# A fused graph layer, attention and expert layer: the scores' two inner products become one, and four engines' orders of work are changed

## The chip, the cores and the metric

The kernel runs on one core of a Trainium2 chip. The metric is the device time of one execution in microseconds (us), the median of several. Before the change it is 1489.41 us (three runs, 1488.57 to 1491.38).

## The reference

The input is 128 graphs ("batches") of 128 nodes ("tokens") with 128 features, and a 128x128 adjacency matrix for each graph. Everything is float32. For each graph the reference computes

```
ln1 = layernorm(x)
agg = (adj + eps*I) @ ln1                      # graph layer
h   = silu(rmsnorm(agg @ W1 + b1) * w)         # 512 wide
x1  = x + h @ W2 + b2
ln2 = layernorm(x1)                            # attention and expert layer starts from ln2
hn  = rmsnorm(ln2)
q, k, v = hn @ wq, hn @ wk, hn @ wv            # 4 heads of q, 2 of k and v, 32 wide
q = q*cos + rotate_half(q)*sin                 # the same for k
att = softmax(causal(q @ k.T / sqrt(32)))
x2  = ln2 + (att @ v) @ wo
flat = rmsnorm(x2);  p = softmax(flat @ router)
out  = x1 + x2 + sum over the 2 best of 8 experts of gate * expert(flat)
```

An expert is `(silu(flat@w1) * (flat@w3)) @ w2` with 341 hidden columns.

## The kernel before, in words

There are two stages. The first takes the graphs in 32 groups of four, so that a group is 4 x 128 = 512 columns, and ends by scattering each token's row (with its gates) into a list for its expert in HBM. The second takes 272 tiles of 128 rows from these lists and runs the experts. The change touches only the first stage.

The first stage is a software pipeline of four steps A to D over the groups, and Z ahead of them. In turn i, Z handles group i+1 (load, statistics and first layer norm), A group i (the graph layer up to x1), B group i-1 (norms, q, k, v, rotary products, scores), C group i-2 (softmax, attention, output projection, x2, the choice of experts) and D group i-3 (gates, rows, scatter). Each engine has its own list of steps, written out by hand, in `pipelined(engine, [("C", step), ...])`; in every turn it walks through that list in order, and each step waits on semaphores for what it reads and for what it overwrites. An engine does nothing out of order, so a step that waits holds up all steps behind it. Turns 4 to 30 are one hardware loop; the turns before and after are unrolled. Buffers are single: a tile of the next group overwrites that of this one.

PSUM has eight banks of 512 columns: `pa[0..2]` serve the graph layer, the mean squares, the row sums and the output projection, `pb[0]` values, attention and ranks, `pb[1..4]` serve in turn hn transposed and the keys (`pb[1]`), the two rotary q products (`pb[3]`, `pb[4]`), the scores of the four heads, and the probabilities transposed.

What the change and the prediction touch, by engine, with lines of the kernel before:

- TensorE (PE), in the order of a turn: `aggregate`, the transposes of the probabilities (L1136), `hn_turn` (hn transposed, L1100), `attend` (L1155), `rsum_turn` (L1165), `mean_square` (L1053), `keys` (L1105), `queries_values` (L1110, L1117), `project` (L1042), `spread` (the inverse norm as columns, L1063), `hidden_1` (two of the graph layer's four hidden chunks, L1074; the second waits until x2 and the logits have left its bank), `scores` (four bfloat16 mask products, L1123, then 32 products, L1128: for each graph and head the q*cos part and then the rotated q*sin part against k, accumulated in PSUM; each float32 product is two passes, so 64 records), `ranks` (L1184, waits for `choose`), `hidden_2` (the other two chunks, L1079, each into a bank that VectorE must have emptied), `gnn_out` (two bias products, L1084, then, once all four silus are done, 16 products, L1089).
- VectorE (DVE): `probsT_out` copies the transposed probabilities of heads 0 to 2 out of PSUM (L820), `norm_2` makes hn (L777), `ms_out` the mean square (L716), `ropes_k` (L785, then kT in two instructions, L791, both operands in SBUF), `gates` (five small instructions, L863 to L873), `ropes_q` (the two rotary q products, L798), `x2_out` (L764 to L769), `scale_hid` (one instruction for each hidden chunk, L725), `choose` (the best experts, L844 to L856), `maxes` (row maxima of the scores, L807), `ranked` (L880 to L889), `x1_out` (x1 and its statistics, L739 to L756).
- ScalarE (ACT): `exps` (the softmax's exponentials, L545), the copy of head 3 (L560), `v_out` (L537), `rrms_out` (L520), `norm_1` (ln1, L513), `x2_squares` (L586), `ln2_out` (ln2 as hn times a ratio, L573), `silus` (L525).
- GpSimd (POOL): `rstd_2` (L417), `rrms_2`, `tokens_step`, `sums_out` (x1 + x2, 512 columns, L386), `rrms_1` (L402), `rstd_1` (L391 to L397), `ratio_2` (L423 to L428), `add_epsilon` (adj + eps*I, 512 columns, L381), `ln_logits_out` (L435), `scatter` (eight indirect DMAs, L462).

Of the kernel before, what the change touches and what calls it, by code (L numbers as in the profile page):

```python
# [63 lines left out]
def gnn_attention_moe(nc, t):  # L64
    ctx = ExitStack()
    with ctx:
# [78 lines left out]
        ratio_parts = sb("ratio_parts", [128, 2, PER_GROUP])  # L145
        ratio2 = sb("ratio2", [128, PER_GROUP])
        ln2 = sb("ln2", [128, PER_GROUP, DIM])
# [213 lines left out]
        def _(pool):  # L361
# [93 lines left out]
            def scatter(d):  # L455
# [4 lines left out]
                for k in range(CHOICES):  # L460
                    for n in range(PER_GROUP):
# [4 lines left out]
            pipelined(pool, [("D", tokens_step), ("D", sums_out), ("A", rrms_1), ("Z", rstd_1),  # L466
                             ("B", ratio_2), ("Z", add_epsilon), ("B", ln_logits_out), ("D", scatter), ("A", rstd_2),
# [24 lines left out]
        def _(act):  # L492
# [29 lines left out]
            def silus(a):  # L522
                for c in range(GNN_CHUNKS):
                    act.wait_ge(S("scaled_done"), 4 * a + c + 1)
                    act.activation(hid[:, c, :], hid[:, c, :], ACT.Silu, scale=rmsw[:, c:c + 1]  # L525
                                   ).then_inc(S("silu_done"), 1)

# [40 lines left out]
            def ln2_out(b):  # L568
                act.wait_ge(S("ratio2_done"), b + 1)
                act.wait_ge(S("hn_done"), b + 1)  # L570
                act.wait_ge(S("x2_done"), b)
                for n in range(PER_GROUP):
                    last = act.activation(ln2[:, n, :], hn[:, n, :], ACT.Copy, scale=ratio2[:, n:n + 1])  # L573
# [22 lines left out]
            def numerators(d):  # L596
# [5 lines left out]
                            ("D", numerators), ("D", flat_out), ("C", rsumT_out), ("B", v_out), ("A", rrms_out), ("Z", norm_1), ("C", x2_squares), ("B", ln2_out),  # L602
                            ("A", silus)], once={1: other_weights})
# [37 lines left out]
        def _(dve):  # L641
# [85 lines left out]

            def scale_hid_1(a):
                scale_hid(a, 0, 2)
# [4 lines left out]
            def x1_out(a):  # L734

                for half in range(2):
                    x1 = x1_of(a, half * COLS // 2, (half + 1) * COLS // 2)
                    dve.wait_ge(S("gnn_psum"), 2 * a + half + 1)
                    dve.tensor_tensor(x1, pa[half][:, 0:COLS // 2], x1, ALU.add).then_inc(S("x1_done"), 1)  # L739
                    dve.wait_ge(S("x1_done"), 2 * a + half + 1)  # L740

                    dve.sem_inc(S("x1_seen"), 1)
                    for n in range(2 * half, 2 * half + 2):
                        last = dve.bn_stats(stats2[:, n, :], x1_of(a, n * DIM, (n + 1) * DIM))
                last.then_inc(S("stats2_done"), 1)
                dve.wait_ge(S("stats2_done"), a + 1)
                dve.sem_inc(S("stats2_seen"), 1)
# [5 lines left out]
                dve.wait_ge(S("ratio_parts_done"), a)  # L753
# [18 lines left out]
            def norm_2(b):  # L772
                dve.wait_ge(S("rstd2_done"), b + 1)
                dve.wait_ge(S("hnT_psum"), b)
                dve.wait_ge(S("ln2_done"), b)
# [26 lines left out]

            def maxes(b, heads):
# [6 lines left out]
            def maxes_1(b):  # L810
                maxes(b, range(2))

            def maxes_2(b):
                maxes(b, range(2, HEADS))
# [10 lines left out]
            def probsT_out_2(c):  # L825
# [4 lines left out]
                probsT_out(c, range(2, HEADS - 1))  # L830
# [62 lines left out]
            def slots(d):  # L893
# [105 lines left out]
        def _(pe):  # L999
# [94 lines left out]
            def hn_turn(b, c):  # L1094
                pe.wait_ge(S("hn_done"), b + 1)
                if c is not None:

                    pe.wait_ge(S("pT_done"), 3 * c + 1)
# [254 lines left out]
```

## Time and profile before

The profiled execution took 1486.98 us, its span was 1485.2 us.

| what | before |
|---|---|
| median of three runs | 1489.41 us |
| profiled execution, its span | 1486.98 us, 1485.2 us |
| PE, DVE, ACT, POOL busy over the span | 91%, 63%, 72%, 67% |
| start of one turn's products L1089 to the next one's | 411.07 to 437.04 us |
| first tile of the second stage | about 885 us |

The page of the profile gives busy shares of the whole span. The timeline and the chain of waits give single instructions by their start; a turn is best followed from one start of the graph layer's last products (L1089) to the next, because the turns of the loop repeat each other. PEld is the weight load of TensorE.

### The profile page before, as it was taken

To read this page: it belongs to the slowest core of one execution; us is meant where nothing else is said; L and a number is where in the kernel's file an instruction comes from. 1 tells how busy PE (TensorE), PEld (TensorE's weight loads), DVE (VectorE), ACT (ScalarE), POOL (GpSimd) and SP (SyncE) were. 2 spreads that over 40 slices of the span, in tenths; PEclk is the share of its full clock that TensorE was granted. 3 is DMA by queue.
4 is the path that set the end of the run, shared out by engine and by line. 5 is a ranking of instruction groups with operands and counts; after the bars stand their busy time and mean duration, and the time that the engine had idled before them with its cause. 6 is when DMAs were issued, how large, how long until landed. Compare 5 with 4: busy or idle time off the path is not lost.

```text
span 1485.2 us, 45871 instructions
## 1 busy us (share of the span) xinstructions
PE 1356.8 (91%) x12330; PEld 1119.8 (75%) x12363; DVE 931.7 (63%) x3184; ACT 1074.3 (72%) x2929; POOL 994.4 (67%) x1084
## 2 busy tenths in 40 slices
PE   6999899989989998998999739999999999999997
PEld 4666666666666666666666529999999999999996
DVE  4778787887878788787878734444444444444443
ACT  2687878788787878878787727777777677777774
POOL 2357666676766667676666556777777677776776
PEclk9999999999999999999999959999999999999998
DMA  2711111111111111111110124444444544444443
GB/s 97 242 39 60 47 43 64 43 59 43 60 46 44 63 43 61 43 59 45 45 62 29 36 72 61 64 61 61 64 61 61 74 63 61 63 63 61 62 64 38
DMA packets 124755, 90.13 MB, mean 61 GB/s; under 512 B 17328, under 2 KB 111664, under 8 KB 124464
## 3 DMA queue, kind: packets, MB, share of 16 engines
q0 software_dynamic: 47360, 35.16, 17.2%
q1 hardware_dynamic: 76496, 53.36, 12.3%
q10 hardware_dynamic: 864, 1.19, 0.2%
q8 instruction: 15, 0.25, 0.1%
q14 instruction: 20, 0.16, 0.0%
HBM read 41.88 MB, written 47.78 MB: 60 GB/s over the span
## 4 chain that ended last, share of the span: by engine, by line
PE 67%; DVE 14%; issue 10%; POOL 3%; ACT 3%; DVEq 1%; DMA 1%; SPq 1%; POOLq 0%; ACTq 0%
PE pb L1214 12%; PE pb L1219 11%; PE pa L1089 8%; PE pb L1227 6%; PE pa L1227 6%; PE pb L1128 4%; PE pa L1079 4%; PE pa L1074 2%; PE pb L1155 2%; PE pb L1105 2%; PE pa L1236 2%; PE pa L1053 2%; PE pb L1123 2%; ACT hid L525 2%; DVE hid L725 2%
## 5 line engine op out<-in xcount | busy, mean ns | idle before, releaser
L480 POOL DMA_INDIRECT out<-rope_q,token x272 | 423.5, 1557 | 169.4 <-issue 129.2
L618 ACT ACTIVATE hid<-w13e,attention_pack 128x768 f32 x272 | 254.5, 936 | 143.5 <-issue 134.4
L966 DVE TENSOR_TENSOR probsT<-pb,probsT 128x384 f32<-128x384 f32 x272 | 151.7, 558 | 284.5 <-ACT probsT L633 274.4
L462 POOL DMA_INDIRECT sorted<-rows,slot x256 | 249.4, 974 | 92.6 <-issue 88.0
L1214 PE MATMUL pb<-tokT,hid 128*128 128x128 f32 x1632 | 230.7, 278 | 1.4 <-ACT tokT L625 1.1
L1219 PE MATMUL pb<-tokT,hid 128*128 128x128 f32 x1632 | 227.3, 276 | 0.0
L1214 PEld LDWEIGHTS pb<-tokT,hid 128*128 128x128 f32 x1632 | 204.5, 192 | 6.8 <-issue 4.1
L1219 PEld LDWEIGHTS pb<-tokT,hid 128*128 128x128 f32 x1632 | 204.7, 193 | 0.0
L545 ACT ACTIVATE probs<-pb,neg_max 128x128 f32<-128x128 f32 x512 | 182.7, 407 | 0.7 <-DVE neg_max L807 0.3
L1089 PE MATMUL pa<-gnn_pack,hid 128*128 128x128 f32 x1024 | 122.8, 278 | 15.4 <-ACT hid L525 15.4
L1089 PEld LDWEIGHTS pa<-gnn_pack,hid 128*128 128x128 f32 x1024 | 116.7, 192 | 21.5 <-ACT hid L525 21.5
L633 ACT ACTIVATE probsT<-pb 128x384 f32<-128x384 f32 x272 | 128.3, 472 | 2.0 <-PE pb L1214 2.0
L545 ACT ACTIVATION_READ_ACCUMULATOR probs<-pb,neg_max 128x1 f32 x512 | 125.8, 246 | 0.0
L1227 PE MATMUL pb<-w2e,probsT 128*128 x816 | 113.4, 275 | 0.6 <-issue 0.6
L1227 PE MATMUL pa<-w2e,probsT 128*128 x816 | 113.4, 275 | 0.1
L725 DVE SCALAR_TENSOR_TENSOR hid<-pa,early_pack,rrms_cols 128x512 f32<-128x512 f32 x128 | 95.6, 748 | 26.4 <-PE pa L1074 20.7
L417 POOL TENSOR_TENSOR rstd<-var,minus_half 128x4 f32<-128x4 f32 x32 | 33.3, 1039 | 115.9 <-DVE var L754 115.9
L1227 PEld LDWEIGHTS pb<-w2e,probsT 128*128 128x128 f32 x816 | 101.8, 192 | 0.8 <-issue 0.8
L1227 PEld LDWEIGHTS pa<-w2e,probsT 128*128 128x128 f32 x816 | 101.8, 192 | 0.3 <-issue 0.3
L807 DVE TENSOR_REDUCE neg_max<-pb 128x4 f32<-128x512 f32 x128 | 82.0, 683 | 30.1 <-PE pb L1128 30.1
L537 ACT COPY v<-pb 128x288 f32<-128x288 f32 x32 | 12.8, 399 | 118.0 <-PE pb L1117 118.0
L1136 PEld LDWEIGHTS pb<-early_pack,probs 128*128 128x128 f32 x512 | 56.7, 143 | 45.3 <-ACT probs L545 45.3
(197 smaller groups left out, 2773.3 us busy)
## 6 DMA issues: line engine op xcount, KB each, us to landing
probs<-sorted SPq DMA_DIRECT2D x272, 66.0 KB, 2.0
xs<-in_x SPq DMA_DIRECT2D x32, 256.0 KB
adj_in<-in_adj SPq DMA_DIRECT2D x32, 256.0 KB
out<-xs SPq DMA_DIRECT2D x32, 256.0 KB
out<-rope_q,token POOLq DMA_INDIRECT x272, 3.3
sorted<-rows,slot POOLq DMA_INDIRECT x256, 2.3
w13e<-in_w13e SPq DMA_DIRECT2D x1, 3072.0 KB, 12.4
out<-zero_rows SPq DMA_DIRECT2D x1, 2048.0 KB
```

The lines of the kernel that those rows point to most:

```text
L462: pool.indirect_dma_start(t["sorted"][:], bass.IndirectOffsetOnAxis(ap=slot[:, n, k:k + 1], axis=0), rows[:, n, :], None).then_inc(scatter ...
L480: pool.indirect_dma_start(t["out"][:], bass.IndirectOffsetOnAxis(ap=token[:, u:u + 1], axis=0), expert_out[:, u, :], None, compute_op=ALU. ...
L545: last = act.activation(probs[:, h, n * 128:(n + 1) * 128], pb[1 + h][:, n * 128:(n + 1) * 128], ACT.Exp, bias=neg_max[:, h, n:n + 1], acc ...
L618: act.activation(w13[:, u % 2, :], w13e[:, bass.ds(expert, 1), :].rearrange("p e n -> p (e n)"), ACT.Copy, scale=norm2[:, 0:1]).then_inc(S ...
L633: act.activation(act_g[:, u % 2, :], pb[u % 2][:, 0:HID_WIDE], ACT.Silu).then_inc(S("g_done"), 1)
L725: dve.scalar_tensor_tensor(hid[:, c, :], pa[c % 2][:], b1g[:, c:c + 1], rrms_cols[:], ALU.add, ALU.mult).then_inc(S("scaled_done"), 1)
L807: dve.tensor_reduce(neg_max[:, h, :], pb[1 + h][:].rearrange("p (b s) -> p b s", b=4), X_AXIS, ALU.max, negate=True).then_inc(S("max_done" ...
L966: dve.tensor_tensor(hhT[:, u % 2, :], pb[2 + u % 2][:, 0:HID_WIDE], act_g[:, u % 2, :], ALU.mult).then_inc(S("hh_done"), 1)
L1089: last = pe.matmul(pa[n // 2][:, cols(n % 2)], hid[:, c, cols(n)], w2g[:, c, :], start=False, stop=(n % 2 == 1 and c == GNN_CHUNKS - 1))
L1214: last = pe.matmul(pb[u % 2][:, cols(c)], w13[:, u % 2, cols(c)], tokT[:, u % 2, :], start=True, stop=True)
L1219: last = pe.matmul(pb[2 + u % 2][:, cols(c)], w13[:, u % 2, cols(HID_CHUNKS + c)], tokT[:, u % 2, :], start=True, stop=True)
L1227: last = pe.matmul((pb[4], pa[2])[u % 2][:, 0:DIM], hhT[:, u % 2, cols(c)], w2e[:, bass.ds(e, 1), c, :].rearrange("p e n -> p (e n)"), sta ...
```

## The change

TensorE: `scores` is split into `masks` (the mask products) and `scores`, which now does one product for each graph and head, on the sum of the two rotary q parts: 16 products in place of 32. The order becomes `hidden_1`, `masks`, `hidden_2`, `ranks`, `scores`, `gnn_out`. VectorE: a new step `q_sum` adds the two parts, both in SBUF, between the scalings of hidden chunks 0 and 1; `gates` moves ahead of `ms_out`, `ranked` ahead of `maxes`, the maxima are taken three and one, with the fourth between the halves of `x1_out`; the copy of head 2 leaves VectorE. ScalarE: it copies heads 2 and 3; `ln2_out` computes ln2 from x1 by a scale and a bias and moves to step C, between `rsumT_out` and `norm_1`; `v_out` and `rrms_out` follow `norm_1`; `x2_squares` stands between the second and the third silu. GpSimd: `rstd_1`, then `rrms_1`, `add_epsilon` and `ratio_2` with two small instructions more.

```
-                pool.tensor_tensor(ratio_parts[:, 1, :], var2[:, 1, :], rstd2[:], ALU.mult)
-                pool.tensor_tensor(ratio_parts[:, 0, :], var2[:, 0, :], minus_half[:], ALU.pow
-                                   ).then_inc(S("ratio_parts_done"), 1)
-                pool.wait_ge(S("ratio_parts_done"), b + 1)
                 pool.wait_ge(S("ln2_done"), b)
-                pool.tensor_tensor(ratio2[:], ratio_parts[:, 0, :], ratio_parts[:, 1, :], ALU.mult
-                                   ).then_inc(S("ratio2_done"), 1)
+                pool.tensor_tensor(var_rstd2[:], var2[:, 1, :], rstd2[:], ALU.mult)
+                pool.tensor_tensor(minus_mean2[:], zeros[:], mv2[:, :, 0], ALU.subtract)
+                pool.tensor_tensor(ln_rstd2[:], var2[:, 0, :], minus_half[:], ALU.pow).then_inc(S("ln_rstd2_done"), 1)
+                pool.wait_ge(S("ln_rstd2_done"), b + 1)
+                pool.tensor_tensor(ln_shift2[:], minus_mean2[:], ln_rstd2[:], ALU.mult)
+                pool.tensor_tensor(ratio2[:], ln_rstd2[:], var_rstd2[:], ALU.mult).then_inc(S("ratio2_done"), 1)
...
-            pipelined(pool, [("D", tokens_step), ("D", sums_out), ("A", rrms_1), ("Z", rstd_1),
-                             ("B", ratio_2), ("Z", add_epsilon), ("B", ln_logits_out), ("D", scatter), ("A", rstd_2),
+            pipelined(pool, [("D", tokens_step), ("D", sums_out), ("Z", rstd_1), ("A", rrms_1),
+                             ("Z", add_epsilon), ("B", ratio_2), ("B", ln_logits_out), ("D", scatter), ("A", rstd_2),
                              ("C", rrms_2)],
...
-                act.wait_ge(S("pT_psum"), 4 * c + 4)
                 act.wait_ge(S("y_psum"), c)
-                act.copy(probsT[:, HEADS - 1, :], pb[HEADS][:]).then_inc(S("pT_last_done"), 1)
+                for h in range(2, HEADS):
+                    act.wait_ge(S("pT_psum"), 4 * c + h + 1)
+                    act.copy(probsT[:, h, :], pb[1 + h][:]).then_inc(S("pT_last_done"), 1)
...
+            def ln2_out(c):
+                act.wait_ge(S("ratio2_done"), c + 1)
+                act.wait_ge(S("x2_done"), c)
+                for n in range(PER_GROUP):
+                    last = act.activation(ln2[:, n, :], x1_of(c, n * DIM, (n + 1) * DIM), ACT.Identity,
+                                          scale=ln_rstd2[:, n:n + 1], bias=ln_shift2[:, n:n + 1])
                 last.then_inc(S("ln2_done"), 1)
...
-                            ("D", numerators), ("D", flat_out), ("C", rsumT_out), ("B", v_out), ("A", rrms_out), ("Z", norm_1), ("C", x2_squares), ("B", ln2_out),
-                            ("A", silus)], once={1: other_weights})
+                            ("D", numerators), ("D", flat_out), ("C", rsumT_out), ("C", ln2_out), ("Z", norm_1), ("B", v_out), ("A", rrms_out),
+                            ("A", silus_1), ("C", x2_squares), ("A", silus_2)], once={1: other_weights})
...
+            def stats_2(a):
                 dve.wait_ge(S("stats2_done"), a + 1)
+                dve.wait_ge(S("ratio2_done"), a)
...
+            def q_sum(b):
+                dve.wait_ge(S("qk_done"), 2 * b + 2)
+                dve.tensor_tensor(rope_q[:, 0, :], rope_q[:, 0, :], rope_q[:, 1, :], ALU.add
+                                  ).then_inc(S("q_summed"), 1)
...
-            pipelined(dve, [("C", probsT_out_1), ("B", norm_2), ("C", probsT_out_2), ("A", gram_product),
-                            ("Z", stats_1), ("D", slots), ("A", ms_out), ("C", yT_out), ("B", ropes_k), ("D", gates),
-                            ("B", ropes_q), ("C", x2_out), ("A", scale_hid_1), ("C", choose),
-                            ("B", maxes_1), ("A", scale_hid_2), ("B", maxes_2), ("C", ranked), ("A", x1_out)],
+            pipelined(dve, [("C", probsT_out_1), ("B", norm_2), ("C", sums_inverse), ("A", gram_product),
+                            ("Z", stats_1), ("D", slots), ("D", gates), ("A", ms_out), ("C", yT_out), ("B", ropes_k),
+                            ("B", ropes_q), ("C", x2_out), ("A", scale_hid_0), ("B", q_sum), ("A", scale_hid_1), ("C", choose),
+                            ("A", scale_hid_2), ("C", ranked), ("B", maxes_1), ("A", x1_first), ("B", maxes_2),
+                            ("A", x1_second), ("A", stats_2)],
...
-            def scores(b):
+            def masks(b):
                 pe.wait_ge(S("qk_done"), 2 * b + 2)
                 for h in range(HEADS):
                     pe.matmul(pb[1 + h][:], ident_bf[:], mask_rows[:], start=True, stop=False)
-                for n in range(PER_GROUP):
-                    for r in range(2):
-                        for h in range(HEADS):
-                            part = slice(32 * h, 32 * h + 32)
-                            last = pe.matmul(pb[1 + h][:, cols(n)], rope_q[part, r, cols(n)], kT[part, cols(n)],
-                                             start=False, stop=(n == 3 and r == 1))
+
+            def scores(b):
+                pe.wait_ge(S("q_summed"), b + 1)
+                for n in range(PER_GROUP):
+                    for h in range(HEADS):
+                        part = slice(32 * h, 32 * h + 32)
+                        last = pe.matmul(pb[1 + h][:, cols(n)], rope_q[part, 0, cols(n)], kT[part, cols(n)], start=False,
+                                         stop=(n == 3))
                 last.then_inc(S("s_psum"), 1)
...
-                           ("Ab", spread), ("Ac", hidden_1), ("B", scores), ("Cab", ranks), ("A", hidden_2),
+                           ("Ab", spread), ("Ac", hidden_1), ("B", masks), ("A", hidden_2), ("Cab", ranks), ("B", scores),
                            ("A", gnn_out)], once={0: gram_weights, 1: other_weights})
```

## Rows read from the trace of the kernel before

**Rows 1.** The page's first line.

```profile
span 1485.2 us, 45871 instructions
```

**Rows 2.** Stretch, its length, busy PE PEld DVE ACT POOL, PE clock, DMA share, GB/s.

```profile
94.00:800.00 706.00, 641.45 (x6105) 449.00 (x6128) 554.98 (x1959) 550.38 (x1793) 484.30 (x680) 1.00 0.16 51
```

**Rows 3.** Chain of waits, one turn: start, us, engine, tile, line.

```profile
411.07 3.85 PE pa L1089 x32
...
420.36 0.27 issue
...
429.20 1.12 PE pa L1074 x2
...
431.19 2.00 PE pb L1128 x64
...
433.62 1.83 PE pa L1079 x4
...
437.04 3.85 PE pa L1089 x32
```

**Rows 4.** Timeline, PE, first hidden chunk: start, us, engine, line, operands [idle before].

```profile
427.86 1.02 PE L1074 MATMUL pa<-agg,gnn_pack 128*128 128x512 f32 x2
```

**Rows 5.** Timeline of the same turn, DVE.

```profile
421.89 0.38 DVE L704 BATCH_NORM_AGGREGATE mv<-stats 128x2 f32<-128x6 f32 x4 [0.18 <-DVE stats L698]
...
424.81 1.39 DVE L791 TENSOR_TENSOR kT<-rope_k 64x512 f32<-64x512 f32 x2
...
427.03 1.29 DVE L798 TENSOR_TENSOR rope_q<-pb,attention_pack 128x512 f32<-128x512 f32 x2
...
428.99 0.15 DVE L769 TENSOR_TENSOR logits<-pa,ln_logits 128x8 f32<-128x8 f32 x1
429.06 0.74 DVE L725 SCALAR_TENSOR_TENSOR hid<-pa,early_pack,rrms_cols 128x512 f32<-128x512 f32 x1
...
431.03 0.36 DVE L844 MAX8 sorted<-logits 128x8 f32<-128x8 f32 x4
...
432.21 0.22 DVE L856 TENSOR_TENSOR chosen<-routing_pack,order 128x64 bf16<-128x64 f32 x1
```

**Rows 6.** Timeline of the same turn, POOL.

```profile
420.57 1.29 POOL L386 TENSOR_TENSOR xs<-xs,x 128x512 f32 x1
...
423.48 1.02 POOL L402 TENSOR_TENSOR rrms<-ms,minus_half 128x4 f32<-128x4 f32 x1 [1.61 <-DVE ms L716]
...
424.91 1.46 POOL L395 TENSOR_TENSOR rstd<-var,minus_half 128x4 f32<-128x4 f32 x1
...
428.08 1.27 POOL L381 TENSOR_TENSOR adj_eps<-adj_in,eps_ident 128x512 f32<-128x512 f32 x1
```

**Rows 7.** Timeline of the same turn, ACT.

```profile
419.27 0.59 ACT L560 COPY probsT<-pb 128x512 f32<-128x512 f32 x1 [0.75 <-PE pb L1136]
...
426.65 0.40 ACT L537 COPY v<-pb 128x288 f32<-128x288 f32 x1 [3.73 <-PE pb L1117]
...
430.09 0.30 ACT L586 ACTIVATE x_sq<-x 128x128 f32<-128x128 f32 x1
...
431.69 1.26 ACT L573 ACTIVATE ln<-hn,ratio 128x128 f32<-128x128 f32 x4
...
432.97 1.28 ACT L525 ACT_TABLE_LOAD   x1
...
434.26 2.73 ACT L525 ACTIVATE hid<-hid,gnn_pack 128x512 f32<-128x512 f32 x4
```

**Rows 8.** Timeline at the second stage's first tile, PE and ACT.

```profile
886.18 1.62 PE L1214 MATMUL pb<-tokT,hid 128*128 128x128 f32 x6 [0.63 <-ACT tokT L625]
...
887.18 1.28 ACT L633 ACT_TABLE_LOAD   x1
```

**Rows 9.** Timeline of a later, unrolled turn: POOL, then DVE.

```profile
809.85 1.28 POOL L386 TENSOR_TENSOR xs<-xs,x 128x512 f32<-128x512 f32 x1
...
810.03 1.12 DVE L897 CAST slot<-slot_f 128x8 int32<-128x8 f32 x1
```

More of the change, by code:

```diff
@@ L144, in gnn_attention_moe @@
         rstd2 = sb("rstd2", [128, PER_GROUP])
-        ratio_parts = sb("ratio_parts", [128, 2, PER_GROUP])
+        var_rstd2 = sb("var_rstd2", [128, PER_GROUP])
         ratio2 = sb("ratio2", [128, PER_GROUP])
+        ln_rstd2 = sb("ln_rstd2", [128, PER_GROUP])
+        minus_mean2 = sb("minus_mean2", [128, PER_GROUP])
+        ln_shift2 = sb("ln_shift2", [128, PER_GROUP])
         ln2 = sb("ln2", [128, PER_GROUP, DIM])
@@ L520, in rrms_out, with silus @@
                 act.copy(rrms_cols[:], pb[0][:]).then_inc(S("rrms_cols_done"), 1)
-            def silus(a):
-                for c in range(GNN_CHUNKS):
+            def silus(a, chunks):
+                for c in chunks:
                     act.wait_ge(S("scaled_done"), 4 * a + c + 1)
@@ L526, in silus, with silus_1, silus_2 @@
                                    ).then_inc(S("silu_done"), 1)
+            def silus_1(a):
+                silus(a, range(2))
+            def silus_2(a):
+                silus(a, range(2, GNN_CHUNKS))
             def hnT_out(b):
@@ L566, in rsum_widen @@
                          ).then_inc(S("rsum_wide_done"), 1)
[L568 to L571, printed above, removed]
+            def ln2_out(c):
+                act.wait_ge(S("ratio2_done"), c + 1)
+                act.wait_ge(S("x2_done"), c)
                 for n in range(PER_GROUP):
-                    last = act.activation(ln2[:, n, :], hn[:, n, :], ACT.Copy, scale=ratio2[:, n:n + 1])
+                    last = act.activation(ln2[:, n, :], x1_of(c, n * DIM, (n + 1) * DIM), ACT.Identity,
+                                          scale=ln_rstd2[:, n:n + 1], bias=ln_shift2[:, n:n + 1])
                 last.then_inc(S("ln2_done"), 1)
@@ L726, in scale_hid, with scale_hid_0, x1_half, x1_first @@
                                              ALU.add, ALU.mult).then_inc(S("scaled_done"), 1)
+            def scale_hid_0(a):
+                scale_hid(a, 0, 1)
             def scale_hid_1(a):
-                scale_hid(a, 0, 2)
+                scale_hid(a, 1, 2)
             def scale_hid_2(a):
                 scale_hid(a, 2, 4)
[L734 to L745, printed above, removed]
+            def x1_half(a, half):
+                x1 = x1_of(a, half * COLS // 2, (half + 1) * COLS // 2)
+                dve.wait_ge(S("gnn_psum"), 2 * a + half + 1)
+                dve.tensor_tensor(x1, pa[half][:, 0:COLS // 2], x1, ALU.add).then_inc(S("x1_done"), 1)
+                dve.wait_ge(S("x1_done"), 2 * a + half + 1)
+                dve.sem_inc(S("x1_seen"), 1)
+                for n in range(2 * half, 2 * half + 2):
+                    last = dve.bn_stats(stats2[:, n, :], x1_of(a, n * DIM, (n + 1) * DIM))
+                return last
+            def x1_first(a):
+                x1_half(a, 0)
+            def x1_second(a):
+                x1_half(a, 1).then_inc(S("stats2_done"), 1)
+            def stats_2(a):
                 dve.wait_ge(S("stats2_done"), a + 1)
+                dve.wait_ge(S("ratio2_done"), a)
                 dve.sem_inc(S("stats2_seen"), 1)
@@ L774, in norm_2 @@
                 dve.wait_ge(S("hnT_psum"), b)
-                dve.wait_ge(S("ln2_done"), b)
                 for n in range(PER_GROUP):
@@ L810, in maxes_1 @@
             def maxes_1(b):
-                maxes(b, range(2))
+                maxes(b, range(3))
             def maxes_2(b):
-                maxes(b, range(2, HEADS))
+                maxes(b, range(3, HEADS))
             def probsT_out(c, heads):
@@ L823, in probsT_out_1, with sums_inverse @@
                 probsT_out(c, range(2))
-            def probsT_out_2(c):
+            def sums_inverse(c):
                 dve.wait_ge(S("probs_done"), 4 * c + 4)
@@ L829, in probsT_out_2 @@
                 dve.reciprocal(rsum[:], prob_sums[:]).then_inc(S("rsum_done"), 1)
-                probsT_out(c, range(2, HEADS - 1))
             def yT_out(c):
@@ L1096, in hn_turn @@
                 if c is not None:
-                    pe.wait_ge(S("pT_done"), 3 * c + 1)
+                    pe.wait_ge(S("pT_done"), 2 * c + 1)
                 for n in range(PER_GROUP):
@@ L1145, in attend @@
             def attend(c, a):
-                pe.wait_ge(S("pT_done"), 3 * c + 3)
-                pe.wait_ge(S("pT_last_done"), c + 1)
+                pe.wait_ge(S("pT_done"), 2 * c + 2)
+                pe.wait_ge(S("pT_last_done"), 2 * c + 2)
                 pe.wait_ge(S("v_done"), c + 1)
```

1 line of the change is left out of this document (removed).

## The prediction

> **What bounds the kernel now.** I read the page first, then the busy time by stretch, then the chain of waits and the timelines of one turn. In the stretch 94 to 800 us TensorE is busy 641 of 706 us at the full granted clock (2.4 GHz), and no other engine comes near that [rows 2]. So the first stage is close to TensorE's work, and what can be won is work taken off TensorE or time in which it stands still. The second stage is not touched, and I leave its time as it is.
>
> The chain of waits shows one turn as the distance between two starts of the graph layer's last products: 437.04 - 411.07 = 25.97 us [rows 3]. All clock times below are those of this turn, and the new turn's length is the new time of the second start less 411.07. The reader is to see three things in it. The scores take 2.00 us, ahead of hidden_2 with 1.83 us, and only after both do the last scalings, silus and the products follow. TensorE stands 0.27 us between hn's transposes and `attend`. And it stands before the second half of hidden_1: that starts at 429.20, when the logits are out of its bank (428.99 + 0.15 = 429.14 [rows 5]), while the first half ended at 427.86 + 1.02 = 428.88 [rows 4].
>
> **The change part by part, up to `attend`.** VectorE loses one copy of 512 columns, ScalarE gets it. ScalarE stood 0.75 us before its own copy and that one takes 0.59 [rows 7], so the new copy fits in front of it and moves nothing. `attend` no longer waits for VectorE's last copy. Bounds: between 0 and the whole 0.27 us of idle [rows 3]; I take 0.2, since the waits themselves still have to be read. Everything on TensorE up to the first half of hidden_1 is work without a gap and moves by the same 0.2: it ends at 428.68.
>
> **From the keys to x2.** `gates` lies now between kT (end 424.81 + 1.39 = 426.20) and the rotary q (427.03): 0.83 us [rows 5]. In its new place it stands before `ms_out`; POOL's mean-square power waited 1.61 us for that [rows 6], and a copy is gone from the same stretch, so it costs nothing there. If that cover were gone, `rrms_1` would be late by up to 0.83, and its reader `spread` stands behind keys, queries, values and projection on TensorE. By this alone the logits end at 429.14 - 0.2 - 0.83 = 428.1, ahead of the first half's end, and hidden_1 runs through.
>
> But GpSimd's new order brings `add_epsilon` (512 columns, 1.27 us) from 428.08 forward. `sums_out` ends at 420.57 + 1.29 = 421.86 [rows 6]. The next group's means were done at 421.89 + 0.38 = 422.27 [rows 5], and come some 0.6 earlier without the copy (0.59 on ScalarE [rows 7]). Then rstd_1: its power began 0.41 after the step before it (424.91 against 423.48 + 1.02); with a power of 1.02 as `rrms_1` shows and 0.2 for the shift, an estimate, it ends at 423.5. `rrms_1` ends at 424.5, and `add_epsilon` would run from 424.5 to 425.8. kT, two instructions with both operands in SBUF, would run from 424.6 to 426.0: the two meet. Today kT meets only the short power of rstd_1, which is 1.46 us long there against 1.02 for the same form elsewhere [rows 6], so the two engines do hold each other up. How VectorE fares against a long GpSimd operation is seen in a later turn: a cast of eight columns lasted 1.12 us and ended at 811.15, when `sums_out`, begun before it, had ended at 811.13 [rows 9]. I take the same here: kT loses 1.27 us. Bounds: 0 (GpSimd waits for both halves of kT) and 1.27 (it goes first, or in between). Then kT ends at 424.5 + 1.27 + 1.39 = 427.2, rotary q 1.29 later at 428.45, and the logits after 429.14 - 428.32 = 0.82 more, at 429.3. The first scaling, 0.08 ahead of the logits' end today, starts at 429.25, 0.2 later than today: the gain from `gates` is eaten.
>
> The Trainium skill's "SBUF — State Buffer", section "SBUF: two separate sides", says that VectorE and GpSimd share a pair of ports as an exclusive lock: an operation of VectorE with two SBUF inputs and one of GpSimd that reads SBUF don't share it, and whichever starts second is fully blocked. By that rule the 1.27 us are lost whichever way the two fall unless both halves of kT go first; the cast above agrees, and no run here shows kT itself blocked.
>
> **ScalarE up to the silus.** `ln2_out` moves into the 3.73 us for which ScalarE stands before `v_out` [rows 7]. Its four instructions take 1.26 today; with a bias as well I take 1.6, an estimate, and as much for `norm_1`, which also moves there: 3.2 us, 0.5 less than the cover, or 0.3 as the values come 0.2 earlier. If the cover were short, `v_out` and then `spread` would be late by the rest. The 1.26 us of `ln2_out` ahead of the silus go.
>
> **From the first scaling to the products.** Today this takes 437.04 - 429.06 = 7.98 us. New, VectorE: scaling 0.74; q_sum, which the trace does not show, 0.69 as half of kT's 1.39 (bounds 0.64, half of rotary q, and 1.96, the same behind a GpSimd operation of 1.27); scaling 0.74; `choose` from 431.03 to 432.21 + 0.22, 1.40; two scalings 1.48; then the last silu 2.73 / 4 = 0.68 and 0.1 for hand-offs: 5.83 us, so the products start at 429.25 + 5.83 = 435.1. `ranked` and the maxima come behind that, beside the products, where VectorE waits today.
>
> ScalarE: second scaling done at 429.25 + 2.17 = 431.42, second silu 432.1, squares 431.69 - 430.09 = 1.60 to 433.7, two silus 435.1. This needs the silu's table load (1.28 us) to be over by then. It is issued ahead of the wait: at the second stage's first tile the load starts at 887.18 while the products its silu waits for run until 886.18 + 1.62 = 887.80 [rows 8]. So it starts once `rrms_out` has ended, a good us ahead.
>
> TensorE: second half of hidden_1 and masks 431.19 - 429.20 = 1.99 us from 429.35, hidden_2 1.83, ranks 433.62 - 433.19 = 0.43, scores on one part instead of two 1.00 (bounds 1.00 and 2.00): 434.6, then two short bias products of under 0.3 each, 435.1 at most. The three engines come out together, so 435.1 it is, and 1.0 us more or less on one of them would not be won in full.
>
> **The sum.** New turn 435.1 - 411.07 = 24.03 us, 1.94 less than 25.97. From the products to hn's transposes nothing changes: the fourth maximum fills VectorE's wait for the second half of x1. The 32 groups give 31 turns with both A and B, and the last turns lose what q_sum and the late scores cost without an A; I count 30. 30 x 1.94 = 58 us. The profiled execution took 1486.98 us (1.8 beside its span [rows 1]), so 1429; it was 2.4 below the median of the runs, and for the median I say 1489.4 - 58 = 1431 us, own range 1422 to 1441.
>
> **Rivals.** (a) GpSimd loses against kT, or arrives later than I reckon. Then the first scaling waits for the first half of hidden_1, 428.68 + 0.07 = 428.75, the products start at 434.6, a turn is won 2.45 us, and the time is 1489.4 - 74 = 1416. For it: the two starts are 0.1 apart by sums of estimates. Against: any overlap is enough.
> (b) The table load stands behind the wait for the first scaling. Then it ends at 429.99 + 1.28 = 431.27, and two silus, squares and two silus (1.36 + 1.60 + 1.36) end at 435.6: 1.44 a turn, 1446. Against it: rows 8.
> (c) Slower: `x2_squares` stands now between silus. All squares of the trace run under the exponentials' table; if the silu's table lacks them, each turn loads twice more, on ScalarE's chain and with no slack. 2 x 1.28 moves the products to 437.7, 0.6 later than today: 1489.4 + 19 = 1508. It decides from two loads on; one would still be 0.7 faster. Against it: copies and identities run under both tables today, and squares are as simple.
> The Trainium skill's "ScalarE: Activation LUTs", "What ACT_TABLE_LOAD costs", gives 2.66 us for every switch, 1283 ns and a drain; the silus begin 0.01 us after their load of 1.28 (432.97, 434.26 [rows 7]), so the trace shows no drain. With 2.66 each, (c) would come out at some 1590.
>
> **How the numbers follow.** Forecast 0.50, (a) 0.25, (b) 0.13, (c) 0.05; 0.07 remain for a wait that I overlook and that gives back most of the gain, half of it faster. The range 1412 to 1454 holds forecast, (a) and (b). Runs of this kernel lie within 0.2% of each other, which I take as what can be told from no change. Faster by more 0.91, within 0.03, slower 0.06.
>
> **What would show it.** A turn of 24.0 us; 32 records of L1128's kind in 1.0 us; kT lasting 2.6 us over its two instructions, beside `add_epsilon` (forecast), or 1.4 (a); the silu's table load starting before the first scaling has ended, or after (b); two table loads a turn, or four (c); `attend` 0.2 us after hn's transposes less than today. The forecast is wrong if the turn is above 24.6 or below 23.7 us.

## The result, and the profile after

The changed kernel takes 1414.25 us (median of 4 runs, 1413.65 to 1417.66) beside 1489.3 us for the kernel before, timed with it: a ratio of 0.950 (95% interval 0.949 to 0.951). Its profiled execution took 1414.34 us. The page's first line, beside [rows 1]:

```profile
span 1412.5 us, 43941 instructions
```

TensorE's busy time in the repeating turns (stretch, its length, busy PE, PEld, DVE, ACT, POOL, PE clock, DMA share, GB/s), beside [rows 2]:

```profile
94.00:740.00 646.00, 609.65 (x5285) 432.94 (x5281) 582.02 (x1969) 575.69 (x1850) 511.13 (x738) 1.00 0.17 56
```

TensorE was busy 91% of its stretch before and is 94% now; VectorE went from 79 to 90%, ScalarE from 78 to 89%. The engines have moved closer together, and this is what the experiments turn on.

The chain of waits over one turn (start, us, engine, tile, line), beside [rows 3]. L1113 is the graph layer's last products, L1124 hn's transposes, L810 kT, L735 the scalings, L824 the new sum, L596 the squares, L528 the silus:

```profile
378.45 2.07 PE pa L1113 x16
...
387.14 0.65 PE pb L1124 x4
...
391.90 0.06 DVE kT L810
...
392.60 0.33 DVE kT L810
393.02 1.28 issue
394.30 1.29 DVE rope_q L817 x2
...
396.33 0.74 DVE hid L735
397.08 0.60 DVE rope_q L824
397.67 0.72 DVE hid L735
...
399.05 0.40 ACT x_sq L596 x2
...
401.25 0.71 ACT hid L528
402.01 1.05 PE pa L1113 x7
```

The turn is 402.01 - 378.45 = 23.56 us, 2.41 less than the 25.97 of before. Before, the chain ran through TensorE from the logits to the products; now it runs through VectorE from the keys to the second scaling and then through ScalarE, and comes back to TensorE only at the products. Over the run the products' starts give 28 turns that together are 66.3 us shorter, 1.6 us ahead of them, 2.4 in the last turn and 2.4 between that and the second stage: 72.7 us, the whole difference of the two spans. The second stage takes what it took.

The rows of the same turn, VectorE first, beside [rows 5]:

```profile
391.90 2.37 DVE L810 TENSOR_TENSOR kT<-rope_k 64x512 f32<-64x512 f32 x2
...
396.33 0.74 DVE L735 SCALAR_TENSOR_TENSOR hid<-pa,early_pack,rrms_cols 128x512 f32<-128x512 f32 x1
396.99 0.69 DVE L824 TENSOR_TENSOR rope_q<-rope_q 128x512 f32<-128x512 f32 x1
397.64 0.75 DVE L735 SCALAR_TENSOR_TENSOR hid<-pa,early_pack,rrms_cols 128x512 f32<-128x512 f32 x1
...
399.63 1.40 DVE L735 SCALAR_TENSOR_TENSOR hid<-pa,early_pack,rrms_cols 128x512 f32<-128x512 f32 x2
```

GpSimd, beside [rows 6]:

```profile
391.96 1.76 POOL L384 TENSOR_TENSOR adj_eps<-adj_in,eps_ident 128x512 f32<-128x512 f32 x1
```

ScalarE, beside [rows 7]:

```profile
395.15 0.59 ACT L523 COPY rrms_cols<-pb 128x512 f32<-128x512 f32 x1 [1.01 <-PE pb L1087]
395.75 1.28 ACT L528 ACT_TABLE_LOAD   x1
397.11 0.72 ACT L528 ACTIVATE hid<-hid,gnn_pack 128x512 f32<-128x512 f32 x1
398.42 0.72 ACT L528 ACTIVATE hid<-hid,gnn_pack 128x512 f32<-128x512 f32 x1 [0.59 <-DVE hid L735]
...
400.64 1.32 ACT L528 ACTIVATE hid<-hid,gnn_pack 128x512 f32<-128x512 f32 x2
```

TensorE's end of the turn:

```profile
400.44 1.17 PE L1154 MATMUL pb<-kT,rope_q 32*128 32x128 f32 x32
401.55 0.39 PE L1108 MATMUL pa<-b_terms,sum_terms 128*128 128x256 bf16 x2
402.01 2.16 PE L1113 MATMUL pa<-gnn_pack,hid 128*128 128x128 f32 x17
```

The bias products end at 401.94 and the last silu at 401.96, so two engines arrive together. kT and `add_epsilon` met: each is longer than alone, 2.37 us instead of 1.39 and 1.76 instead of 1.27. The silu's table load begins as soon as the copy is out, while its silu waits for a scaling that ends at 397.07.

### The profile page after: what moved, and what is told of

It reads as the page before. It is cut to its first block, busy times and chain, and to the rows that moved or that the text cites. A ratio compares the mean times of both kernels' runs of the same rounds, so it can differ in the third digit from the quotient of the medians.

```text
span 1412.5 us, 43941 instructions
## 1 busy us (share of the span) xinstructions
PE 1319.0 (93%) x11338; PEld 1097.6 (78%) x11339; DVE 957.2 (68%) x3184; ACT 1100.2 (78%) x2961; POOL 1022.0 (72%) x1148
## 4 chain that ended last, share of the span: by engine, by line
PE 55%; DVE 18%; issue 13%; ACT 7%; POOL 4%; DVEq 2%; DMA 1%; ACTq 0%; POOLq 0%; SPq 0%
PE pb L1240 13%; PE pb L1245 12%; PE pb L1253 6%; PE pa L1253 6%; PE pa L1113 5%; DVE hid L735 3%; ACT x_sq L596 3%; DVE rope_q L817 3%; ACT hid L528 2%; PE pb L1129 2%; PE pb L1181 2%; PE pa L1262 2%; PE pa L1077 2%; DVE xs L751 2%; POOL sorted L465 2%
## 5 line engine op out<-in xcount | busy, mean ns | idle before, releaser
L465 POOL DMA_INDIRECT sorted<-rows,slot x256 | 252.6, 987 | 91.6 <-issue 88.4
L1113 PEld LDWEIGHTS pa<-gnn_pack,hid 128*128 128x128 f32 x1024 | 116.7, 192 | 12.1 <-ACT hid L528 12.1
L1113 PE MATMUL pa<-gnn_pack,hid 128*128 128x128 f32 x1024 | 122.8, 278 | 3.2 <-ACT hid L528 0.9
L528 ACT ACTIVATE hid<-hid,gnn_pack 128x512 f32<-128x512 f32 x128 | 88.6, 714 | 25.1 <-DVE hid L735 22.9
L735 DVE SCALAR_TENSOR_TENSOR hid<-pa,early_pack,rrms_cols 128x512 f32<-128x512 f32 x128 | 92.9, 745 | 8.4 <-PE pa L1098 5.7
L635 ACT COPY tokT<-pa 128x128 f32<-128x128 f32 x272 | 72.4, 266 | 24.0 <-PE pa L1262 6.4
L1162 PE MATMUL pb<-early_pack,probs 128*128 128x128 f32 x512 | 77.5, 285 | 11.5 <-ACT probs L554 11.2
```

The costliest lines, as they stand in the source:

```text
L465: pool.indirect_dma_start(t["sorted"][:], bass.IndirectOffsetOnAxis(ap=slot[:, n, k:k + 1], axis=0), rows[:, n, :], None).then_inc(scatter ...
L735: dve.scalar_tensor_tensor(hid[:, c, :], pa[c % 2][:], b1g[:, c:c + 1], rrms_cols[:], ALU.add, ALU.mult).then_inc(S("scaled_done"), 1)
L1113: last = pe.matmul(pa[n // 2][:, cols(n % 2)], hid[:, c, cols(n)], w2g[:, c, :], start=False, stop=(n % 2 == 1 and c == GNN_CHUNKS - 1))
L1162: last = pe.transpose(pb[1 + h][:, cols(n)], probs[:, h, cols(n)], ident[:])
```

## The experiments

The theory from these rows: in the last part of a turn, from the `rrms_cols` copy to the products, three runs of work (instructions on one engine that follow each other almost without a gap) end within tenths of a microsecond of each other, on TensorE, on ScalarE and on VectorE. A part of the change is then worth what it takes off the run that ends last, and only down to the next. The rival is the reading with which the prediction began: TensorE's work bounds the stage, and the parts add up.

All kernels that were timed, with the turn read from the products' starts. The ratio stands against the kernel before, timed alongside each. The diffs below are shortened, and their lines on matmuls tell in words what a loop does.

| kernel | us | ratio, 95% interval | turn, us |
|---|---|---|---|
| before | 1489 | 1 | 25.97 |
| changed | 1414.25 | 0.950 (0.949 to 0.951) | 23.56 |
| e1: changed, `add_epsilon` later | 1405.22 | 0.9445 (0.9429 to 0.9460) | 23.29 |
| e5: e1, sum later | 1404.95 | 0.9437 (0.9422 to 0.9453) | 23.22 |
| e2: changed, without the sum | 1430.45 | 0.9619 (0.9603 to 0.9635) | 24.14 |
| e7: changed, `norm_1` back | 1436.44 | 0.9648 (0.9632 to 0.9664) | 24.34 |
| e4: changed, `gates` back | 1438.98 | 0.9675 (0.9659 to 0.9691) | 24.35 |
| e8: changed, TensorE's order back | 1466.63 | 0.9853 (0.9837 to 0.9870) | 25.23 |
| e3: before with the sum | 1495.26 | 1.0061 (1.0043 to 1.0079) | 25.85, seven of 27.48 |
| e9: before with the sum and both products | 1490.27 | 1.0002 (0.9991 to 1.0013) | 25.97 |
| e10: before with `norm_1` earlier | 1490.05 | 1.0011 (1.0001 to 1.0020) | 25.97 |
| e11: before with the sum and `norm_1` earlier | 1471.14 | 0.9883 (0.9866 to 0.9899) | 25.38 |

**Does GpSimd hold kT up?**

```diff
-  ("Z", add_epsilon), ("B", ratio_2), ("B", ln_logits_out),
+  ("B", ratio_2), ("Z", add_epsilon), ("B", ln_logits_out),
```

> The changed kernel with add_epsilon put back behind ratio_2 in GpSimd's order, nothing else. Theory: in the changed kernel add_epsilon (512 columns, both operands in SBUF) and kT hold each other up; kT lasts 2.37 us instead of 1.39 and delays rotary q, x2 and the first scaling. Then here kT takes 1.39 again, add_epsilon 1.27 instead of 1.76, the first scaling waits for the first half of hidden_1 and starts some 0.28 us earlier; 0.28 x 30 turns = 8 us, so about 1406 us. Rival 1: the blocking costs nothing, since the first scaling would wait as long for TensorE: kT 1.39, time 1414. Rival 2: add_epsilon now meets q_sum, which has two SBUF operands too, and blocks it instead: q_sum up to 1.9 us, 1414 to 1435.

It came out at 1405.22 us, 9 below the changed kernel. VectorE's and then GpSimd's rows of its timeline:

```profile
388.26 1.39 DVE L810 TENSOR_TENSOR kT<-rope_k 64x512 f32<-64x512 f32 x2
...
392.48 0.75 DVE L735 SCALAR_TENSOR_TENSOR hid<-pa,early_pack,rrms_cols 128x512 f32<-128x512 f32 x1 [0.49 <-PE pa L1098]
...
391.05 1.27 POOL L384 TENSOR_TENSOR adj_eps<-adj_in,eps_ident 128x512 f32<-128x512 f32 x1
```

With `add_epsilon` behind the short powers, kT and it have their own lengths back. Most of the 0.98 us turns into waits: the first scaling now stands 0.49 us until hidden_1's first half is done. It starts 8.98 us after hn's transposes instead of 9.19, the products 5.63 after it instead of 5.68, and so the turn gains 0.26. The meeting cost the change 8 us by the ratios, 9 by the two times.

**What is the sum worth in the new order?**

```diff
-  ("A", scale_hid_0), ("B", q_sum), ("A", scale_hid_1),
+  ("A", scale_hid_0), ("A", scale_hid_1),
...
-  32 matmuls on rope_q[part, 0]
+  64 matmuls on rope_q[part, 0] and rope_q[part, 1]
```

> The changed kernel with the two products of the scores as before (64 records) and without q_sum; all new orders kept. Theory: TensorE, VectorE and ScalarE come out together at the last products, so the sum is worth most of its 1.0 us on TensorE: the scores start at the same time, last 2.0 instead of 1.0 us and set the turn, 23.55 + 0.9 = 24.4 us, about 1440 us. Rival: the gain is in the new order alone and ScalarE's silus set the turn; without q_sum they come 0.6 earlier: 23.0 us, about 1396.

Measured 1430.45 us, between the two but on the theory's side: the sum is worth 0.58 us a turn. TensorE's rows:

```profile
407.55 2.07 PE L1154 MATMUL pb<-kT,rope_q 32*128 32x128 f32 x64
409.55 0.39 PE L1108 MATMUL pa<-b_terms,sum_terms 128*128 128x256 bf16 x2
409.78 1.39 PE L1113 MATMUL pa<-gnn_pack,hid 128*128 128x128 f32 x11
```

The products follow the bias products directly: TensorE ends last. The scores are 0.90 us longer, and 0.58 of it shows. VectorE's 0.69 us for the sum win nothing by being dropped, since the second scaling then waits for hidden_1.

**The same sum in the kernel before.**

```diff
-  ("C", x2_out), ("A", scale_hid_1), ("C", choose),
+  ("C", x2_out), ("A", scale_hid_0), ("B", q_sum), ("A", scale_hid_1), ("C", choose),
...
-  64 matmuls on rope_q[part, 0] and rope_q[part, 1]
+  wait for q_summed; 32 matmuls on rope_q[part, 0]
```

> The kernel before with only q_sum (between the scalings of chunks 0 and 1) and one product for each graph and head; all orders as before. Theory: the scores lose 1.0 us, but ranks then waits for choose, which q_sum delays, so 0.6 us a turn are won: about 1471 us; the rest of the gain of the change is in the orders. Rival 1: the sum brings most of the change's gain, 1.5 us a turn or more: 1444 or less. Rival 2: q_sum on VectorE costs as much as TensorE saves: 1485 to 1507.

Measured 1495.26 us, 0.6% slower than before: the expectation missed, and with it the reading that work off TensorE is time won. ScalarE's rows of a turn whose products start at 411.55:

```profile
402.73 0.59 ACT L520 COPY rrms_cols<-pb 128x512 f32<-128x512 f32 x1 [1.01 <-PE pb L1071]
403.22 1.65 ACT L513 ACTIVATE ln<-xs,shift,rstd 128x128 f32 x4
...
406.37 1.26 ACT L573 ACTIVATE ln<-hn,ratio 128x128 f32<-128x128 f32 x4
407.64 1.28 ACT L525 ACT_TABLE_LOAD   x1
408.94 2.56 ACT L525 ACTIVATE hid<-hid,gnn_pack 128x512 f32<-128x512 f32 x4
```

ScalarE has no gap from its copy to its last silu, and the products wait 0.93 us for it. So a turn is 0.1 shorter, not 0.9. The slowdown is a second thing. Two turns of the same kernel, TensorE's row of the products:

```profile
227.35 3.84 PE L1097 MATMUL pa<-gnn_pack,hid 128*128 128x128 f32 x32 [0.93 <-ACT hid L525]
...
253.20 5.47 PE L1097 MATMUL pa<-gnn_pack,hid 128*128 128x128 f32 x32 [0.93 <-ACT hid L525]
```

The same 32 products take 1.63 us longer in the second, and 27.48 - 25.85 is 1.63. The granted clock around it, in stretches of 4 us:

```profile
248.00:252.00 4.00, 3.23 (x44) 1.56 (x36) 3.58 (x13) 3.97 (x10) 3.09 (x4) 1.00 0.29 107
252.00:256.00 4.00, 3.07 (x18) 2.88 (x19) 1.78 (x6) 3.97 (x12) 3.09 (x4) 0.77 0.20 67
256.00:260.00 4.00, 4.00 (x31) 4.00 (x31) 1.82 (x6) 3.09 (x17) 0.53 (x1) 0.81 0.06 18
```

Of the two levels, 2.4 GHz is 1.00 and 1.2 GHz is 0.50; 0.77 and 0.81 mix them:

```profile
254.20:257.50 3.30, 3.30 (x18) 3.30 (x17) 0.91 (x3) 3.29 (x19) 1.92 (x2) 0.50 0.18 61
```

Before that TensorE had stood still for 0.93 us ahead of the products; in the kernel before that wait is 0.47, as it is in e9 below. Seven turns fell so, 11.4 us in all; without them this kernel's span would lie 6 us under that of before. This is the profiled execution, the fastest of the four (1492.38 us); the others took 1495.07 to 1499.92.

**Is it the clock or the sum?** Against e3, TensorE gets its work back, and the scores hold the sine part twice:

```diff
   wait for q_summed
-  32 matmuls on rope_q[part, 0]
+  64 matmuls on rope_q[part, 0] and rope_q[part, 1]
```

> Edit: the kernel before with the sum on VectorE between the first two scalings, but with both products on TensorE, 64 matmuls, all behind the sum (the scores then hold the sine part twice). It differs from e3_sum_alone (1495.3 us) in TensorE's work alone: 0.9 us a turn more. In e3 seven turns took 27.48 us and the others 25.85; in the long ones the granted clock fell to 0.68 to 0.81 in the stretch where gnn_out starts, and TensorE had been less busy than before. Theory: the long turns come from the clock, the clock from TensorE's idle time; with the work back in, the clock stays at 1.00, no turn is long, and every turn is the kernel's before, 25.97, or up to 0.2 longer for the sum on VectorE: 1488 to 1494 us, with mean clock 0.984. Rival: the sum itself costs e3 its time (VectorE's 0.69 us in a full stretch): then slower than e3, by up to 0.9 us a turn: 1500 to 1522 us.

Measured 1490.27 us, every turn 25.97. The busy times and the clock of its turns:

```profile
94.00:800.00 706.00, 641.87 (x6107) 449.45 (x6134) 569.27 (x1990) 550.37 (x1798) 487.59 (x679) 1.00 0.16 51
```

With the scores' work back on TensorE the clock holds at 1.00. Over whole executions the mean clock is 0.973 to 0.976 in all four of e3 and 0.981 to 0.984 in all ten of e9. The sum on VectorE is still in and costs a turn nothing. So e3's loss needs TensorE's missing work, but that alone does not bring the clock down: e11 below has the scores of e3, waits 0.47 us ahead of the products as the kernel before does, and no turn of it falls. Its turns:

```profile
94.00:780.00 686.00, 615.59 (x5164) 422.35 (x5192) 566.56 (x1976) 554.97 (x1787) 496.22 (x676) 1.00 0.16 52
```

Nor does the longer wait alone: in e7 below TensorE waits 0.86 us at the same place, in a turn of 24.34, and its clock stays at 1.00. Why seven turns of 28 fell in e3, and not all or none, no run here settles.

**Was ScalarE's run the bound, and of which kernel?** First the changed kernel with `norm_1` back in its old place:

```diff
-  ("C", ln2_out), ("Z", norm_1), ("B", v_out), ("A", rrms_out), ("A", silus_1),
+  ("C", ln2_out), ("B", v_out), ("A", rrms_out), ("Z", norm_1), ("A", silus_1),
```

> Edit: the changed kernel with norm_1 (1.65 us of ScalarE) back behind the copy of rrms_cols, ahead of the silus, where the kernel before has it; everything else as changed, TensorE's order too. Theory (ScalarE's stretch from the rrms_cols copy to the last silu is what ends the turn, and the change won by emptying it): the table load starts 1.65 us later, at 397.39 of the turn whose gnn_out starts at 402.01; the 0.59 us for which the second silu waits is used up; squares and silus end 1.06 us later: turn 24.6, 30 turns, 32 us: 1446 us. Rival (TensorE alone sets the turn, ScalarE has room): no change, 1414 us.

Measured 1436.44 us, 0.78 a turn instead of 1.06. ScalarE's rows:

```profile
406.85 0.59 ACT L523 COPY rrms_cols<-pb 128x512 f32<-128x512 f32 x1 [1.01 <-PE pb L1087]
407.33 1.65 ACT L516 ACTIVATE ln<-xs,shift,rstd 128x128 f32 x4
409.00 1.28 ACT L528 ACT_TABLE_LOAD   x1
410.29 1.33 ACT L528 ACTIVATE hid<-hid,gnn_pack 128x512 f32<-128x512 f32 x2
```

The run is without a gap again and ends last. The load starts 2.15 us after the copy instead of 0.60, so 1.55 later and not 1.65. Its silu follows it 0.07 us sooner. From the first silu's start to the second's end it takes 1.33 us instead of 2.03, as the second no longer waits: 0.70 is taken up there, not the 0.59 of the expectation. 1.55 - 0.07 - 0.70 is the 0.78.

Then the kernel before with `norm_1` ahead, alone and with the sum:

```diff
-  ("A", rrms_1), ("Z", rstd_1),
+  ("Z", rstd_1), ("A", rrms_1),
...
-  ("C", rsumT_out), ("B", v_out), ("A", rrms_out), ("Z", norm_1),
+  ("C", rsumT_out), ("Z", norm_1), ("B", v_out), ("A", rrms_out),
```

> Edit: the kernel before, with one part of the change alone: norm_1 (1.65 us of ScalarE) ahead of v_out, and for it rstd_1 ahead of rrms_1 on GpSimd. Putting it back into the changed kernel (e7_norm1_back) cost 0.79 us a turn. Theory (in the kernel before two runs of work end within 0.2 us of each other ahead of gnn_out: ScalarE's from the rrms_cols copy to the last silu, and the one from TensorE's scores over the third and fourth hidden products and VectorE's scalings): with ScalarE's shortened by 1.65 us the other ends last, the last scaling at 411.94 and one silu behind it in the turn whose gnn_out starts at 412.83 (read in e9, whose turn is that of before): 0.2 us a turn, 1483 us (1480 to 1488). Rival (the parts add up, each worth in the kernel before what it is worth in the changed one): 0.79 us a turn, 24 us: 1465 us.

> Edit: the kernel before, with the sum and single product of e3_sum_alone and the earlier norm_1 of e10_norm1_alone together. Alone, the sum took 0.1 us off a turn (25.85 instead of 25.97, the seven turns at a lower clock apart), and norm_1 by the theory 0.2. Theory: together they shorten both runs; squares 403.6 to 405.2, ln2_out to 406.5, table load to 407.8, third silu behind the scaling that ends at 409.45, fourth at 410.2 to 410.9, gnn_out at 411.0 in the turn of e3 where it starts at 411.55: turn 25.3, 0.65 under before, 20 us: 1468 us where the clock holds at 1.00, and up to 12 more where turns fall to the lower clock as in e3 (less likely, since TensorE waits less ahead of gnn_out). Rival (parts add up): 0.3 us a turn at most by what each brings alone, 1479 us or more.

Alone 1490.05 us and a turn of 25.97: nothing, where the theory allowed 0.2 and the rival 0.79. With the sum 1471.14 us and 25.38. ScalarE's rows of the first:

```profile
409.17 1.33 ACT L525 ACTIVATE hid<-hid,gnn_pack 128x512 f32<-128x512 f32 x2
411.38 1.58 ACT L525 ACTIVATE hid<-hid,gnn_pack 128x512 f32<-128x512 f32 x2 [0.87 <-DVE hid L725]
```

and of the second:

```profile
401.24 1.34 ACT L525 ACTIVATE hid<-hid,gnn_pack 128x512 f32<-128x512 f32 x2
402.82 1.58 ACT L525 ACTIVATE hid<-hid,gnn_pack 128x512 f32<-128x512 f32 x2 [0.24 <-DVE hid L725]
```

Alone, ScalarE's gain becomes a wait for the third scaling, which hangs on hidden_2 and on VectorE's maxima of the scores, both behind the scores. With the scores halved as well that wait is 0.24, and 0.59 us a turn are won. Two edits, worth 0.00 and 0.12 us a turn one at a time, are worth 0.59 together: the two runs ended together.

**TensorE's order, and `gates`.**

```diff
-  ("B", masks), ("A", hidden_2), ("Cab", ranks), ("B", scores), ("A", gnn_out)
+  ("B", masks), ("B", scores), ("Cab", ranks), ("A", hidden_2), ("A", gnn_out)
```

> Edit: the changed kernel with TensorE's old order of the last part: masks, scores and ranks ahead of the third and fourth hidden products, the sum and ScalarE's order as changed. Theory: scores start when the masks are in (398.3), ranks wait for chosen (399.72) and end at 400.1, then the two hidden products take 1.88 us, their scalings and silus follow, gnn_out starts at 403.3 instead of 402.01: 1.3 us in a turn, 30 turns, 39 us: 1453 us. Rival (TensorE's order is free, since it does the same work either way, and only its sum counts): 1414 us.

Measured 1466.63 us: the order is worth 1.67 us a turn, more than reckoned and the largest single part. VectorE's row:

```profile
399.36 1.61 DVE L735 SCALAR_TENSOR_TENSOR hid<-pa,early_pack,rrms_cols 128x512 f32<-128x512 f32 x2 [1.57 <-PE pa L1103]
```

VectorE waits 1.57 us for hidden_2, ScalarE behind it, and TensorE then 0.47 for the last silu. The expectation had put the products 1.3 us behind the end of hidden_2; a scaling and a silu, one behind the other, take 1.6.

```diff
-  ("D", slots), ("D", gates), ("A", ms_out), ("C", yT_out), ("B", ropes_k), ("B", ropes_q),
+  ("D", slots), ("A", ms_out), ("C", yT_out), ("B", ropes_k), ("D", gates), ("B", ropes_q),
```

> The changed kernel with gates back between kT and the rotary q products. Theory: these 0.83 us lie on the chain that sets the turn (kT, rotary q, x2, first scaling), so they come back in full: 24.4 us a turn, about 1439 us. Rival: kT and what follows have slack behind TensorE (values, projection, spread, first half of hidden_1), and the gates are hidden at either place: 1414 to 1420.

Measured 1438.98 us, 0.79 a turn: what `gates` takes on VectorE appears in full, since in the changed kernel VectorE's run from the keys to the scalings sets the time.

**A step beyond.**

```diff
  add_epsilon later, as in e1, and
-  ("A", scale_hid_0), ("B", q_sum), ("A", scale_hid_1), ("C", choose),
+  ("A", scale_hid_0), ("A", scale_hid_1), ("B", q_sum), ("C", choose),
```

> Edit: the changed kernel with add_epsilon behind ratio_2 (as in e1_eps_after_ratio, 1405.2 us) and, on VectorE, q_sum behind the second scaling instead of ahead of it. In e1 the second scaling ran 393.74 to 394.46 behind the sum (393.14, 0.69 us), ScalarE's second silu waited 0.39 us for it, and gnn_out waited 0.32 us for the last silu (398.11). Theory: ScalarE's run from the second silu to the last ends last in e1; with the sum behind it the scaling ends at 393.88, the four squares and two silus end 0.39 earlier, and gnn_out starts when TensorE has done the bias products, at 397.79: 0.32 us less in a turn of 23.29, 30 turns, 9.6 us: 1396 us. The scores don't move, since ranks ahead of them wait for chosen, which ends at the same time in both orders. Rival: the later sum holds the scores back and with them the bias products: then 1405 or more.

Measured 1404.95 us: the same as e1, where 1396 was expected. VectorE's rows:

```profile
390.19 1.50 DVE L735 SCALAR_TENSOR_TENSOR hid<-pa,early_pack,rrms_cols 128x512 f32<-128x512 f32 x2 [0.48 <-PE pa L1098]
391.61 0.68 DVE L824 TENSOR_TENSOR rope_q<-rope_q 128x512 f32<-128x512 f32 x1
...
393.53 1.41 DVE L735 SCALAR_TENSOR_TENSOR hid<-pa,early_pack,rrms_cols 128x512 f32<-128x512 f32 x2
```

From the first scaling to the fourth VectorE works without a gap, in either order. The wait of the second silu is gone (0.39 us in e1) and one of 0.27 for the third scaling has come. It was again a second run close behind the one that was shortened. Both versions beat the changed kernel by 8 to 9 us.

## Why the prediction was right, and where it was not

The forecast was 1431 us and the result 1414, inside the range of 1412 to 1454 but below the likeliest case's own 1422 to 1441. The turn, forecast at 24.03, was 23.56, under the 23.7 below which the prediction called itself wrong. So by its own test the prediction missed the turn: the steps from hn's transposes to the products were right in kind, three of their sizes were too cautious, and the opening, on what bounds the kernel, did not hold. That 1414 lies inside the range is in part luck: the likeliest case ended at 1422, and the range reached down to 1412 for rival (a), whose mechanism did not occur.

- `attend`: forecast 0.2 us earlier, with 0.27 as the bound. Hn's transposes are now followed without idle time, so it was the whole 0.27.
- kT against `add_epsilon`: that they would meet was right, the size was not. The forecast took `add_epsilon`'s whole 1.27 us; kT lost 2.37 - 1.39 = 0.98. The chain shows kT's two instructions at 391.90 and 392.60. `add_epsilon` began 0.06 us after the first, was held up by it by some 0.5, and then held up the second. By the forecast the first scaling started 9.54 us after hn's transposes (9.35 before, and 0.2 later by the sum of that step); it starts after 9.19. This is the largest miss, 0.35 us, of which 0.29 is kT and 0.07 `attend`.
- From the first scaling to the products: 5.83 forecast, 5.68 measured, out of two misses of opposite sign. VectorE's five steps were summed to 5.05 us by their full lengths; they end after 4.70 (399.63 + 1.40 - 396.33), since each starts a little before the one ahead of it is over. Behind them 0.78 were allowed, and it took 0.98, since ScalarE with the squares between its silus ended last, not VectorE. The sum itself took 0.69, the half of kT that was taken for it.
- The count of 30 turns was right: 72.7 us by 2.41 are 30.2. The two misses above, 0.35 and 0.15, less 0.05 that the stretch from the products to hn's transposes takes longer (8.69 us, 8.64 before), and 0.02 from the forecast's rounding, are the 0.47 us of the turn, and those are 14 of the 17 us; the rest is that the forecast added back 2.4 us by which the profiled execution of before lay under its median, and that of the changed kernel lay at its own.

The measured time is nearly that of rival (a), 1416, but not for its reason: (a) let GpSimd lose, with kT at 1.39, and here kT was held up. What (a) described is e1, at 1405; the misses above then lowered that too. Rival (b) is refuted by the load at 395.75, under way while the first scaling still ran, and (c) by the count of loads, 30 ahead of the groups' silus and 31 ahead of exponentials in the first stage, one of each in a turn: the squares run between silus without a load. The Trainium skill's "ScalarE: Activation LUTs", section "What ACT_TABLE_LOAD costs", adds a drain of 1.38 us to each switch; in e7's rows the silu starts at 410.29 behind a load that ends at 409.00 + 1.28 = 410.28, so there is none in these turns.

The Trainium skill's "SBUF — State Buffer", section "SBUF: two separate sides", has the later of the two operations wait for the whole of the earlier one. The rows agree, instruction by instruction and to within 0.14 us: `add_epsilon` waited for kT's first half and ended 1.13 us after it (1.27 alone), kT's second half waited for `add_epsilon` and ended 0.55 after it (0.69 alone). The prediction's reading of it, that all 1.27 us are lost unless both halves go first, left out that the lock can change hands between the halves. The cast that it took for agreement [rows 9] has one SBUF input, not the two of that rule.

The opening did not hold. It said that what can be won is work taken off TensorE or time in which it stands still; e3 took 0.9 us off TensorE and won 0.1, the clock apart. What held was the sentence that three engines come out together. In the kernel before, too, ScalarE went from the squares at 430.09 to the last silu at 434.26 + 2.73 = 436.99, 0.05 us ahead of the products [rows 7], with no gap above 0.06 us. The chain of waits showed TensorE's scores and hidden_2 instead [rows 3], one of two runs that ended together. The forecast came out near because the change shortens these runs together, and because its last part had been summed engine by engine.

Undone one at a time, four parts cost the changed kernel 0.58 (sum), 0.78 (`norm_1`), 0.79 (`gates`) and 1.67 us a turn (TensorE's order): 3.82 together, though the whole change brought 2.41. They can't be added, and the worth of each depends on which others are in.

## What to carry to other kernels

Before a cost on one engine is called the bound, look on every other engine for a run without gaps that ends at the same point: an edit is worth its size only down to the next such run, and two edits worth 0.00 and 0.12 us a turn alone can be worth 0.59 together. Price a part of a change by undoing it in the new kernel as well as by doing it alone in the old one. Where VectorE works on two SBUF operands, look at what GpSimd starts in that moment; moving the GpSimd operation behind five short ones was worth 8 to 9 us here.

## What the runs showed of the hardware that was not expected

- Less work for TensorE can be slower. In e3 TensorE's scores were 0.9 us shorter a turn, it waited 0.93 us for ScalarE ahead of the products, and in 7 of 28 turns the granted clock fell just there (to 0.50 for the 3.3 us from 254.20), with 1.63 us lost each time. With the work put back (e9) the clock stayed at 1.00, and so it did with the same shorter scores and a wait of 0.47 us (e11).
- Two operations that meet on VectorE and GpSimd can hold each other up by turns: kT lost 0.98 us and `add_epsilon` 0.49, together 1.47, though `add_epsilon` alone lasts 1.27.
